# First and last block of a 16-block mixer: other DMA queues, other shares of the engines, other orders

## The diff under test

In the first block, nine short parameter loads go from the queue of SyncE to GpSimd's, two other small ones behind the gate weights, so the gate weights are issued right behind the other weights. The low parts of the gate weights are made by VectorE and not by GpSimd, and two of the four ahead of the first step. The first spans of block 0 are made by GpSimd, not by ScalarE. Five of the eight high parts of the output weights, and the evacuations of pieces 7 and 8, come earlier in ScalarE's order, and GpSimd's first work is the loads and spans. VectorE's low parts of the output weights come behind the second `x_steps`.

In the last block, `seg` writes to the banks of the finished projection (`IP`) and `ecs` to those of the transposes (`TP`); `seg` goes ahead of `ecs`; the second spans are shared between ScalarE and GpSimd; the root's refinement and the mask of CB go ahead of the output; the decays' last sums go ahead of the states. `states`, `carry` and `keep` of the last chunk of both sequences are left out, as nothing reads them. Behind the last step the second norm, the copies of its transpose and the router are split between ScalarE and VectorE.

```diff
...
+def passes(n):
+    return n < BLOCKS - BATCH
+def st_at(n):
+    return n * Q - max(0, n - (BLOCKS - BATCH))
+def s_at(n):
+    return n * 8 - 4 * max(0, n - (BLOCKS - BATCH))
...
     for c in range(DC):
         sp.dma_start(stage_x[c], w_in[c * P:(c + 1) * P, DI:2 * DI]).then_inc(d_wx[c], 16)
-    sp.dma_start(CW[:, 1:NX, :], conv_w[0:DI, :].rearrange("(h p) t -> p h t", p=P)).then_inc(d_small, 16)
...
     for c in range(DC):
         sp.dma_start(stage_z[c], w_in[c * P:(c + 1) * P, 0:DI]).then_inc(d_wz[c], 16)
+    sp.dma_start(REVS[:, :], table[:, C_LIST + L_REV:C_LIST + L_REV + EXPERTS]).then_inc(d_late, 16)
+    sp.dma_start(GW[:, :, :], gate.rearrange("(c p) e -> p c e", p=P)).then_inc(d_late, 16)
     sp.dma_start(stage_pack, table[:, C_PACK:C_PACK + 4 * P]).then_inc(d_late, 16)
     sp.dma_start(stage_low, table[:, C_LOW:C_LOW + P]).then_inc(d_late, 16)
     sp.wait_ge(v_wx, 2)
...
-    def spans(n):
-        q = 1
+    def spans(n, q=1):
         pool.wait_ge(v_dt, (n + 1) * 2)
-        pool.wait_ge(p_piece, BLOCKS * NC) if last(n) else pool.wait_ge(p_seg, (n * Q + q) * 2)
-        for part, src in zip(terms(n, q), (A1H[n % 2], A1L[n % 2])):
...
         spans(n)
         for s in range(2 * Q):
             mix(n, s)
-        keep(n, b)
...
+            keep(n, b)
         squares(n, b)
-    for c in range(DC):
-        pool.wait_ge(a_wz, c + 1)
-        pool.tensor_tensor(WL[:, c, 0:DI], stage_z[c], WH[:, c, 0:DI].bitcast(F32), ALU.subtract).then_inc(g_wz, 1)
+    pool.dma_start(CW[:, 1:NX, :], conv_w[0:DI, :].rearrange("(h p) t -> p h t", p=P)).then_inc(d_small, 16)
+    pool.dma_start(CW[:, 0, :], conv_w[DI:DI + P, :]).then_inc(d_small, 16)
+    pool.dma_start(SEL[:, :], table[:, C_SEL:C_SEL + HEADS]).then_inc(d_small, 16)
+    with nc.allow_non_contiguous_dma(reason="short vectors, once"):
+        pool.dma_start(CB_[:, 1:NX], conv_b[0:DI].rearrange("(h p) -> p h", p=P)).then_inc(d_small, 16)
+        pool.dma_start(CB_[:, 0:1], conv_b[DI:DI + P].rearrange("(p o) -> p o", o=1)).then_inc(d_small, 16)
+        pool.dma_start(NW[:, :], norm_w.rearrange("(h p) -> p h", p=P)).then_inc(d_small, 16)
+    for t, src in ((AN, a_log), (DSK, d_skip), (DTB, dt_b)):
+        pool.dma_start(t[:, :], src.rearrange("(o h) -> o h", o=1).to_broadcast([P, HEADS])).then_inc(d_small, 16)
     pool.wait_ge(d_const, 16)
+    spans(0, 0)
...
     def seg(n, s):
         q, half = s // 2, s % 2
-        pe.wait_ge(a_a, (n + 1) * 2) if q == 0 else pe.wait_ge(g_a, (n + 1) * 2)
-        if s < 2:
+        if q and last(n):
+            pe.wait_ge(a_a, n * 2 + 1)
+            pe.wait_ge(g_a, n * 2 + 1)
+        elif q:
+            pe.wait_ge(g_a, (n + 1) * 2)
...
+        else:
+            pe.wait_ge(a_a, n * 2)
+        if s < 2 and last(n):
...
+        elif s < 2:
             pe.wait_ge(v_ece, n + 1)
         else:
             pe.wait_ge(a_l, n * 4 + s - 1)
         high, low = (x[:, half * 4:half * 4 + 4, :].rearrange("p h l -> p (h l)") for x in terms(n, q))
-        nc.tensor.matmul(LB[half][:, :], lowR[:, :], high, start=True, stop=False)
-        nc.tensor.matmul(LB[half][:, :], lowR[:, :], low, start=False, stop=True).then_inc(p_seg, 1)
+        bank_of = IP if last(n) else LB
+        nc.tensor.matmul(bank_of[half][:, :], lowR[:, :], high, start=True, stop=False)
+        nc.tensor.matmul(bank_of[half][:, :], lowR[:, :], low, start=False, stop=True).then_inc(p_seg, 1)
     def states(n, q):
...
-        at(pe, v_out, n * 2)
+        pe.wait_ge(v_x, BLOCKS * Q) if last(n) else at(pe, v_out, n * 2)
+        bank_of = TP if last(n) else LB
         for j in range(4):
-            out = LB[j // 2][:, (j % 2) * BT:(j % 2 + 1) * BT]
+            out = bank_of[j // 2][:, (j % 2) * BT:(j % 2 + 1) * BT]
             mm = nc.tensor.matmul(out, packR[:, j * P:(j + 1) * P], ECP[:, :], start=True, stop=True)
         mm.then_inc(p_ecs, 1)
...
-            pe.wait_ge(v_s, n * 8 + 8)
+            pe.wait_ge(v_s, s_at(n + 1))
             pe.wait_ge(v_y, n * 4 + 1)
...
             b_turn(m, c)
             cb(m, c)
+        if back and not front:
+            seg(m, 0)
+            seg(m, 1)
         pieces(0)
         if front:
             dt_turn(n)
...
+        if back and not front:
+            seg(m, 2)
+            seg(m, 3)
         if back:
             states(m, 0)
...
         pieces(5)
         if end and front:
...
             seg(m, 2)
             seg(m, 3)
         pieces(6)
-        if back:
+        if back and passes(m):
             states(m, 1)
...
         if front:
             x_turn(n, b, 0)
+        if n == 0:
...
         if back:
             project(m, 1)
...
-        gate_pieces(6, 7)
+        if n > 0:
+            gate_pieces(6)
+        gate_pieces(7)
         if front and more:
...
             squares(m, c)
+    def last_gates():
+        pe.wait_ge(v_lg, BLOCKS - 1)
+        for q in range(Q):
+            pe.wait_ge(v_xn, 1) if q else pe.wait_ge(a_xn2, BLOCKS * 2 - 1)
+            for c in range(DC):
+                mm = nc.tensor.transpose(TP[c // 2][:, (c % 2) * BT + q * P:(c % 2) * BT + (q + 1) * P],
+                                         XN[:, q, c * P:(c + 1) * P], ident)
+                if q == Q - 1 and c % 2:
+                    mm.then_inc(p_gt, 1)
+        for k in range(2):
+            pe.wait_ge(v_xnt, 1) if k else pe.wait_ge(a_xnt, BLOCKS)
+            for q in range(Q):
+                for c in (2 * k, 2 * k + 1):
...
     u_turn(0)
     over_steps(pe, step)
-    gate_turn(BLOCKS - 1)
-    gates(BLOCKS - 1)
+    last_gates()
 @block.scalar
...
     def decay(n, s):
+        bank_of = IP if last(n) else LB
         act.wait_ge(p_seg, n * 4 + s + 1)
         if s == 0:
             at(act, p_y, n * 4)
         elif s == 2:
             at(act, p_gate, BLOCKS - 2 if known(n) and n == BLOCKS - 1 else n)
-        nc.scalar.activation(M[:, s // 2, (s % 2) * 4:(s % 2) * 4 + 4, :].rearrange("p h l -> p (h l)"), LB[s % 2][:, :], ACT.Exp
+        nc.scalar.activation(M[:, s // 2, (s % 2) * 4:(s % 2) * 4 + 4, :].rearrange("p h l -> p (h l)"), bank_of[s % 2][:, :], ACT.Exp
                              ).then_inc(a_l, 1)
...
+        act.wait_ge(d_late, 8 * 16)
         nc.scalar.mul(OH[:, h, :], stage_out[h // 2][:, (h % 2) * DM:(h % 2 + 1) * DM], NW[:, h:h + 1]).then_inc(a_wo, 1)
-    def spans(n):
+    def spans(n, q=0):
         act.wait_ge(v_dt, (n + 1) * 2)
-        at(act, p_seg, n * Q * 2)
-        for part, src in zip(terms(n, 0), (A1H[n % 2], A1L[n % 2])):
+        if q:
+            act.wait_ge(p_piece, BLOCKS * NC)
+        else:
+            at(act, p_seg, n * Q * 2)
+        for part, src in ((terms(n, q)[0], A1H[n % 2]), (terms(n, q)[1], A1L[n % 2]))[0:2 - q]:
             for h in range(HEADS):
-                op = nc.scalar.mul(part[:, h, :], up, src[:, h:h + 1].bitcast(F32))
...
             if front:
                 for k in which:
                     evac(n, b, k)
-                    if known(n) and n == 0 and 2 <= k < 2 + DC:
-                        gates_high(k - 2)
+                    if known(n) and n == 0 and k < 2:
+                        gates_high(k + 2)
+                    if known(n) and n == 0 and k >= RING:
+                        out_high(k - RING)
...
             xn_turned(n - 2)
         evacs(4, 5)
-        if not front:
-            exps(0)
         if back:
             decay(m, 2)
             decay(m, 3)
         if end and not front:
             root(2, n - 2)
-            norm2(n - 2)
+            exps(0)
         evacs(6)
+        if n == 0:
+            evacs(7, 8)
         if front and more:
             root(0, n + 1)
-        evacs(7, 8)
+        if n > 0:
+            evacs(7, 8)
         if front:
             silu(n, b, 0)
...
                 if front and g:
                     gate_silu(n, b, k)
-                if known(n) and n == 0:
+                if known(n) and n == 0 and k >= 5:
                     out_high(k)
...
             if front and g == 0:
                 silu(n, b, 5)
                 silu(n, b, 6)
+            if end and not front and g == 0:
+                norm2(n - 2)
             if end and not front and g == 2:
                 xn_turned(n - 2)
         if back:
             square(m, c, 3)
         if front and more:
             u_high(n + 1)
+        if last(n):
+            spans(n, 1)
         if front:
...
         nc.scalar.copy(WH[:, c, DI:2 * DI], stage_x[c]).then_inc(a_wx, 1)
         if c == 0:
             u_high(0)
+    gates_high(0)
+    gates_high(1)
     act.wait_ge(d_small, SMALL)
...
     root(2, BLOCKS - 1)
-    norm2(BLOCKS - 1)
-    xn_turned(BLOCKS - 1)
+    act.wait_ge(v_rs[2], BLOCKS * CHAIN[2])
+    nc.scalar.activation(XN[:, 0, :], X2[:, 0, :], ACT.Identity, bias=RS[2][:, 6, 0:1], scale=RS[2][:, 5, 0:1]).then_inc(a_xn2, 1)
+    act.wait_ge(p_gt, BLOCKS * 2 - 1)
+    nc.scalar.copy(XNT[:, 0:2, :].rearrange("p c t -> p (c t)"), TP[0][:, :]).then_inc(a_xnt, 1)
     exps(1)
...
```

(107 more changed lines are left out.)

26 lines of the change are left out of this document (15 added, 11 removed).

## What the kernel has to compute

```python
x = L0_attn_u                                   # (2, 2048, 512)
x = x + mixer(layernorm(x))                     # state-space mixer, 8 heads of 128, state 64
x = x + experts(layernorm(x))                   # 12 experts, top 2, capacity-limited

def mixer(u):
    zxbcdt = u @ W_in.T                         # 2184 columns: z | x | B | C | dt
    dt = softplus(dt + dt_bias)
    xBC = silu(causal_conv4(xBC) + b_conv)
    A_cumsum = cumsum(A * dt)                   # per head, in chunks
    Y_diag = einsum(C, B, exp(segsum(A * dt)), x * dt)
    states = einsum(B, exp(A_last - A_cumsum), x * dt)      # carried from chunk to chunk
    Y_off  = einsum(C, carried_states, exp(A_cumsum))
    g = (Y_diag + Y_off + x * D) * silu(z)
    return (g * rsqrt(mean(g * g) + eps) * norm_w) @ W_out.T
```

## Baseline

| | |
|---|---|
| median of three runs | 1143.94 us |
| profiled execution, time | 1144.8 us |
| profiled execution, span | 1143.0 us |
| PE busy | 1004.7 us, 88% |
| PEld busy (weight loads, beside PE) | 904.2 us, 79% |
| DVE (VectorE) busy | 864.2 us, 76% |
| ACT (ScalarE) busy | 651.4 us, 57% |
| POOL (GpSimd) busy | 363.5 us, 32% |

### Its profile

The page is one execution under the profiler, slowest core; times in us unless marked ns, Lnnn a source line. Parts: engine busy times, 40 slices in busy tenths (PEclk is TensorE's granted clock), DMA queues, the critical chain, the costliest instruction groups (busy, mean ns, idle before and its releaser), DMA issues. The chain is left out here.

```text
span 1143.0 us, 20831 instructions
## 1 busy us (share of the span) xinstructions
PE 1004.7 (88%) x7477; PEld 904.2 (79%) x7477; DVE 864.2 (76%) x2207; ACT 651.4 (57%) x1568; POOL 363.5 (32%) x278
## 2 busy tenths in 40 slices
PE   5689999999999999999999999999999763787730
PEld 5679999999989899999999989999999553565520
DVE  6878878787979797979797979797877657585620
ACT  5746575756666666566666566665756323564520
POOL 1121413131313131313132232313131412678854
PEclk9889999999999999999999999999999875797865
DMA  8010201010101011111111110102010141799864
GB/s 265 22 37 2 74 19 57 20 57 19 57 19 57 35 42 38 39 38 38 38 39 42 34 56 20 63 12 75 1 57 1 39 107 47 210 212 185 170 91 62
DMA packets 47269, 71.29 MB, mean 62 GB/s; under 512 B 12144, under 2 KB 19056, under 8 KB 47152
## 3 DMA queue, kind: packets, MB, share of 16 engines
q1 hardware_dynamic: 37856, 48.46, 13.1%
q0 software_dynamic: 9312, 21.52, 10.3%
HBM read 42.51 MB, written 28.51 MB: 62 GB/s over the span
## 5 line engine op out<-in xcount | busy, mean ns | idle before, releaser
L401 PE MATMUL bank<-uL,WH 128*128 128x256 f32 x1088 | 319.3, 293 | 10.3 <-ACT XC L726 9.5
L401 PE MATMUL bank<-uH,WL 128*128 128x256 f32 x1088 | 308.2, 283 | 0.0
L401 PE MATMUL bank<-uH,WH 128*128 128x256 f32 x1088 | 307.5, 283 | 0.0
L401 PEld LDWEIGHTS bank<-uL,WH 128*128 128x128 f32 x1088 | 207.1, 190 | 20.3 <-issue 7.8
L1050 DVE SCALAR_TENSOR_TENSOR XC<-RAW,CW,XC 128x256 f32<-128x256 f32 x384 | 217.4, 631 | 0.0
L401 PEld LDWEIGHTS bank<-uH,WL 128*128 128x128 f32 x1088 | 207.2, 190 | 2.0
L401 PEld LDWEIGHTS bank<-uH,WH 128*128 128x128 f32 x1088 | 206.8, 190 | 0.0
L718 ACT COPY RAW<-bank 128x256 f32<-128x256 f32 x144 | 54.3, 377 | 146.2 <-DVE XC L1050 94.5
L373 POOL TENSOR_TENSOR XC<-XC 128x512 f32<-128x512 f32 x48 | 62.0, 1293 | 216.7 <-ACT XC L780 214.4
L593 PE MATMUL bank<-OL,GH 128*128 128x512 f32 x256 | 104.2, 407 | 0.0
L593 PE MATMUL bank<-OH,GH 128*128 128x512 f32 x256 | 101.3, 396 | 0.0
(11 more groups left out here) (236 smaller groups left out, 2209.0 us busy)
## 6 DMA issues: line engine op xcount, KB each, us to landing
U<-u SPq DMA_DIRECT2D x16, 512.0 KB, 3.7
X<-u SPq DMA_DIRECT2D x16, 512.0 KB, 3.7
out<-X SPq DMA_DIRECT2D x16, 512.0 KB, 2.8
normed<-XN SPq DMA_DIRECT2D x16, 512.0 KB, 2.8
W<-w SPq DMA_DIRECT2D x12, 256.0 KB, 3.9
W<-w SPq DMA_DIRECT2D x24, 128.0 KB, 4.8
XC<-w_in SPq DMA_DIRECT2D x2, 512.0 KB, 6.1
XD<-w_in SPq DMA_DIRECT2D x2, 512.0 KB, 7.8
```

What stands on the lines that cost most here:

```text
L401: mm = nc.tensor.matmul(out, w[:, c, wcols], x[:, c, ucols], start=k == 0, stop=k == 3 * DC - 1)
```

## Measured

The edit saved 1.4% of the run time.

| | before | changed |
|---|---|---|
| median of four runs | 1144.32 us | 1127.64 us |
| single runs | 1143.16 to 1145.12 | 1125.25, 1126.08, 1129.21, 1131.25 |
| span of the profiled execution | 1143.0 us | 1129.4 us |
| PE busy | 1004.7 us | 1002.6 us |
| DVE busy | 864.2 us | 857.7 us |

The ratio is 0.9856, with a 95% interval of 0.9841 to 0.9871: 16.7 us less. The work is almost the same, so what went was waiting. The single times lie further apart than those before, and the profiled one is the slowest of the four.

What follows compares the result with a forecast made beforehand. PE was taken as busy almost without a gap from block 1 to 14, with chains of waits setting the pace at both ends. -9.5 - 6 - 1.1 - 1.2 = -17.8 us gave 1126.1, with new waits 1128 us, range 1121 to 1136.

Steps and rivals of the forecast that it cites:

- Last block, 6 us forecast: Last block: with free banks and the decays first, GpSimd's masks start about 5 us earlier and all behind moves: -6 us.
- First block, 9.5 us forecast: First block: about 5.5 us from VectorE making the gate weights' low parts, 4 us from ScalarE's lighter load: -9.5 us.
- general allowance of 2 us: Whole kernel: new waits eat some of the gain, so the likeliest time is 1128 us and not the summed 1126.1 us.
- Contention of GpSimd with VectorE, about 5.5 us net forecast: First block: GpSimd's subtractions cost some 8.5 us; four VectorE subtractions of 1.2 us each replace them, leaving about 5.5 us.
- two slowed copies: First block: with the six slow convolution steps, two slowed copies held up ScalarE's evacuations and so PE, by some 8.5 us.
- the sum of 8.5 us: First block: hold-up of PE from slowed convolution steps (8.87 against 2.46 us) and two slowed copies, some 8.5 us.
- ScalarE's lighter load, 4 us forecast: First block: ScalarE loses two spans (2.45 us each), some casts move into idle time, PE becomes the limit: 4 us more.
- States left out, 1.1 us forecast: Step before the last block, where PE is full: the states left out there give 1.1 us.
- Last norm and router shared, 1.2 us forecast: Behind the last step: the shared last norm (1.52 us on ScalarE alone) and copies give 1.2 us.
- The small loads on GpSimd's queue as the way to slower: Step 0: short vectors land some 20 us after 16.7 us, kernel takes about 1147 us; chance of slower 0.03.

## Afterwards

### Why the prediction was right, and where a step of it was off

The kernel was forecast at 1128 us and took 1127.64 us, 16.7 us less than before. **The main cause is that chains of waits at both ends became shorter, while the work stayed the same** (PE busy 1004.7 and 1002.6 us): in the last block GpSimd's masks start 5.9 us sooner behind block 14's root, and in the first block VectorE's steps no longer run beside GpSimd's subtractions (8.87 us for six of them before, 2.46 us now). With the last block's part alone the kernel took 1135.8 us against 1142.2 us, and with the first block's part alone 1135.2 us: 6.4 and 7.0 us.

1. *Last block, 6 us forecast: right in size, by two mechanisms and not one.* The forecast was that the decay sums, in banks that are idle by then and ahead of the output, let GpSimd's masks start 5 us earlier. From block 14's root to the first mask it took 9.75 us and takes 3.84 us, 5.9 us less, and to the heads' first product 16.4 and now 8.9 us. With the old order and banks put back, all else changed, it takes 14.4 us to the heads and the kernel 5.6 us more; the first mask then starts 7.94 us behind the root. So 4.1 of the 5.9 us come from order and banks. The other 1.8 us the forecast did not name: they come with the spans that ScalarE and GpSimd now share. Before, GpSimd still made a span behind the root, and an operation of VectorE beside it took 1.82 us where it takes 0.16 us now. The output now stands between carry and heads and costs nothing, because the masks end later.

   About 0.9 us are given back between the heads and the next root. The heads' first 16 products took 3.40 us and not 2.05. PE had waited 2.73 us for the masks (2.04 us before), and the granted clock of their stretch read 0.57, mostly the 1.2 GHz level, where it read 1.00 before. The windows of PE (core time, PE busy with its count, granted clock, DMA share, GB/s), first of the changed kernel and then of the one before:

```profile
893.60:897.00 3.40, 3.37 (x18) 0.57 0.41 157
```

```profile
907.48:909.50 2.02, 2.02 (x18) 1.00 0.00 0
```

   PE starts its product for the next root 23.95 us behind the heads' start and not 21.23 us: 1.35 us of that is the slower heads, and behind them VectorE's chain now also holds the second norm's steps and the probabilities. In return the root's first operation follows 0.7 us behind the start of that product and not 2.5 us, so it hardly waits for the choice of experts, which stands ahead of it on VectorE.

2. *First block, 9.5 us forecast: near, with waits that the sum left out.* Its size depends on the comparison: 7.0 us with that part alone (5.0 to 8.8 by its interval), and 10.3 us as what the whole (16.7 us) has over the last block's part alone (6.4 us). By the traces up to block 14's root it is 6.4 us in one execution of the changed kernel and 10.0 us in one with the same first block. The forecast's sum took it that nothing new would hold up the start, and left that to a general allowance of 2 us. But ScalarE now casts two gate weights ahead of step 0, in program order, and these wait for their loads:

```profile
17.41 1.05 ACT L841 CAST WH<-SZ 128x1024 fp32r<-128x1024 f32 x1 [0.16 <-DMA SZ<-w_in]
18.67 1.04 ACT L841 CAST WH<-SZ 128x1024 fp32r<-128x1024 f32 x1 [0.21 <-DMA SZ<-w_in]
...
19.73 0.34 ACT L744 COPY SN<-bank 16x256 f32<-16x256 f32 x1
```

   The weights ahead of them came later too. The last two loads of the x weights took 11.8 us from issue to landing and not 7.8, now that the gate weights' loads are issued right behind them, and the cast of the last began at 16.20 us, where both had ended by 15.04 us before:

```profile
14.35 1.05 ACT L970 CAST WH<-XD 128x1024 fp32r<-128x1024 f32 x1 [1.15 <-DMA XD<-w_in]
...
16.20 1.04 ACT L970 CAST WH<-XD 128x1024 fp32r<-128x1024 f32 x1 [0.80 <-DMA XD<-w_in]
```

```profile
13.05 1.99 ACT L903 CAST WH<-XD 128x1024 fp32r<-128x1024 f32 x2
```

   The copy that feeds step 0 came at 16.80 before. PE, which had begun at 13.7 us, was busy for 0.16 us from 18 to 20. In the two traced executions of the changed kernel its matmuls then took 0.41 us each until 26 us; in two executions of other kernels with the same first block they took 0.28 us from 21 us and from 19 us on. The next block starts at 58.4 us in the one case and at 54.5 us in the other. The granted clock reads 1.00 (the 2.4 GHz level) in both. The Trainium skill (TensorE: Matmul & The Clock Gate, Part 1) says that the array starts at half rate and that the length of this ramp differs from run to run of one kernel, and that the trace's clock events can't always be trusted. The trace agrees: 0.41 against 0.28 us at a clock that reads the same, with 3.9 us between two executions. With the casts moved behind the first evacuations the copy came at 15.98 and the fast rate from 17.0 us on, and four single times spread over 2.4 us and not 6.3, but the median was no lower (1127.7 against 1125.6 us). VectorE's chain in step 0 then had two subtractions more; that this is the reason is argued and not shown.

3. *Contention of GpSimd with VectorE, about 5.5 us net forecast: right in mechanism, its size not settled.* Before, six convolution steps took 8.87 us beside GpSimd's subtractions, and 2.46 us alone. The forecast added two slowed copies. The trace has one, and with it the sum of 8.5 us still holds (6.41 and 2.18 us):

```profile
31.70 2.35 DVE L1040 COPY RAW<-TAIL 128x6 f32<-128x6 f32 x1
```

   With the subtractions given back to GpSimd, everything else changed, the kernel took 1129.8 us, 4 to 5 us more by the ratios and 2.2 to 4.2 us by the medians. Three operations of 0.17 us then took over 2 us each. The convolution steps came later and kept their 2.46 us, so it was other operations that were held up than before. In its trace the next block starts at 58.5 us, as late as in the traces of the changed kernel, although PE's fast rate came 3 us sooner. The Trainium skill (GPSIMD Engine Reference, Specifications) has GpSimd share its SBUF interfaces with VectorE, with contention for VectorE operations that have two SBUF inputs or use both ports. By that page the convolution steps, with two SBUF inputs, had to slow down, and the trace agrees with 8.87 against 2.46 us. A plain copy of 0.17 us took 2.27 us; whether it used both ports no run here shows.

4. *ScalarE's lighter load, 4 us forecast: not confirmed.* With the spans and the output weights' casts given back to ScalarE the kernel took 1128.6 us, some 3 us more by ratios whose intervals touch. The next block's low parts then waited 1.14 us for ScalarE, where they wait for nothing in the changed kernel and waited 4.44 us before. In that trace they began sooner (53.3 us) than in the changed kernel's own (55.2 us); its fast rate also came sooner, at 23.0 and not 26.1 us. The size stays open.

5. *States left out, 1.1 us forecast: wrong in size.* The product takes 1.09 us and is gone from the full step, but from block 13's root to block 14's it is 54.33 us before and 54.10 us after, and 54.11 us with the last block's part alone: 0.2 us. PE was busy for 53.35 us there and not 54.03, and waited 0.5 us more for ScalarE. So the forecast was wrong to take PE's time there as the kernel's: as soon as PE had less to do, it waited for ScalarE.

6. *Last norm and router shared, 1.2 us forecast: right.* From block 15's root to the last logits it took 14.04 and takes 12.97 us, 1.07 us less.

7. *The small loads on GpSimd's queue as the way to slower: it did not happen.* The last was issued at 6.91 us and took 8.3 us from issue to landing, so that all were there at about 15.2 us, ahead of the copy at 19.73 us.

The two parts alone add up to 13.4 us and the whole is 16.7 us; their intervals overlap, so this may be chance. Open is what decides in an execution when the fast rate begins. The other queue for the small loads and the new place of PE's gate pieces were not run by themselves.

### What to carry to other kernels

In a stage where no engine is busy throughout, look for the producer that the last arriving wait goes back to, and ask whether it stood behind something it did not need: a bank that another engine has yet to empty, or work of another block ahead of it in program order. Work put ahead of the first step in an in-order engine inherits the wait for its own load, and everything behind it does too. Give an elementwise job to the engine beside which the critical one does not slow down: here 1.22 us on VectorE were cheaper than 2.5 us on GpSimd, which held up short VectorE operations until it had ended. Work taken from a full engine is worth less than its length where another engine is close behind: here 1.09 us of PE's work bought 0.2 us. And where single times of the changed kernel spread more than before, compare two traces of the same instructions before reading a small difference.

### What the runs showed of the hardware that I had not expected

- The same first block ran with matmuls of 0.41 us until 26.06 and 25.81 us in two executions, and with matmuls of 0.28 us from 20.73 and 19.34 us on in two others. The next block's start differed by 3.9 us.
- In the kernel with the subtractions back on GpSimd, PE's matmuls took 0.28 us at 16.4 to 17.1 us, and 0.41 us again behind a wait of 2.06 us, until 23.0 us.
- The granted clock from 20 to 22 us read 1.00 for matmuls of 0.41 as of 0.28 us, so here the duration of one matmul tells the rate and the clock column does not.
- Beside GpSimd's subtraction of 2.4 us a copy of three columns on VectorE took 2.27 us and not 0.17.
- Beside GpSimd's span of 1.90 us an operation on two columns on VectorE took 1.82 us and not 0.16.
